# A Fourier attention stage in which VectorE's order within a batch is rotated and the cross products run on GpSimd

### What is the reference?

```python
def _L2_attn_ref(x, Wq, Wk, Wv):        # applied to layernorm(x), x is 16 x 256 x 128
    EPS = 1e-08
    D = x.shape[-1]
    q = jnp.einsum('bsd,ed->bse', x, Wq)
    k = jnp.einsum('bsd,ed->bse', x, Wk)
    v = jnp.einsum('bsd,ed->bse', x, Wv)
    fk = jnp.fft.rfft(k, axis=-1)
    fk = fk / (jnp.abs(fk) + EPS)
    fq = jnp.fft.rfft(q, axis=-1)
    fq = fq / (jnp.abs(fq) + EPS)
    fv = jnp.fft.rfft(v, axis=-1)
    fkv = jnp.cumsum(fk * fv, axis=-2)
    values_hat = jnp.fft.irfft(fkv * jnp.conj(fq), n=D, axis=-1)
    return x + values_hat
...
    x = x + _L2_attn_ref(_layernorm(x, axis=-1), L2_attn_Wq, L2_attn_Wk, L2_attn_Wv)
```

### What does the change do?

VectorE's step now begins with the next batch's division and products; then it adds the back-transformed result of the batch before to x, multiplies sums and queries of this batch (straight only), adds the squares of the batch after the next, and forms the real part of the product. GpSimd forms the imaginary part: two products and a subtraction. total and qT have two buffers. ScalarE copies the sums at the end of its step instead of at its beginning. TensorE's step is turned queries, projection (three batches ahead instead of two), running sums, back transform. The projection reads the normalised tokens where they lie, and GpSimd's copy to xcur is gone. One more step at the end (drain=1) finishes the last batch.

```diff
--- before.py
+++ after.py
@@ -1369,7 +1369,6 @@
     F2 = 2 * FREQS
     with ExitStack() as ctx:
         sem, sb, begin = stage(nc, m, ctx, "fft")
-        xcur = sb("xcur", [P, 2, SEQ])
         kqv = sb("kqv", [P, 2, 2, 3 * F2])
         square = sb("square", [P, 2, 2 * F2])
         power = sb("power", [P, 2, 2, FREQS])
@@ -1378,22 +1377,23 @@
         prod = sb("prod", [P, 2, F2])
         cross = sb("cross", [P, 2, 2, FREQS])
         kv = sb("kv", [P, 2, 2, F2])
-        qT = sb("qT", [FREQS, 2, SEQ])
-        total = sb("total", [FREQS, 2, SEQ])
+        qT = sb("qT", [FREQS, 2, 2, SEQ])
+        total = sb("total", [FREQS, 2, 2, SEQ])
         straight = sb("straight", [FREQS, 2, SEQ])
         across = sb("across", [FREQS, 2, SEQ])
         final = sb("final", [FREQS, 2, SEQ])
         pb = lambda n: ctx.enter_context(nc.psum_tensor(f"fft_{n}", [P, 512], F32))
         psP, psQ, psC, psX = [pb("psP0"), pb("psP1")], pb("psQ"), pb("psC"), pb("psX")
-        tokens_ready, projected, kqv_ready, dve_step, power_ready, size_ready = (
-            sem("tokens_ready"), sem("projected"), sem("kqv_ready"), sem("dve_step"), sem("power_ready"), sem("size_ready"))
+        projected, kqv_ready, dve_step, power_ready, size_ready = (
+            sem("projected"), sem("kqv_ready"), sem("dve_step"), sem("power_ready"), sem("size_ready"))
         unit_ready, kv_ready, q_turned, qT_ready, total_ready, total_copied, final_ready, out_ready, x_updated = (
             sem("unit_ready"), sem("kv_ready"), sem("q_turned"), sem("qT_ready"), sem("total_ready"), sem("total_copied"),
             sem("final_ready"), sem("out_ready"), sem("x_updated"))
         pool_passed, across_ready, stats_done = sem("pool_passed"), sem("across_ready"), sem("stats_done")
+        across_step, straight_ready = sem("across_step"), sem("straight_ready")
         norm = Norm(m, sem, sb, [pb("turned0"), pb("turned1")], add_to_x=True)
         block = begin()
-        plan = Plan(jobs=BATCHES, weights=1, unroll=2, first=BATCHES, rounds=0, drain=0)
+        plan = Plan(jobs=BATCHES, weights=1, unroll=2, first=BATCHES, rounds=0, drain=1)
         K, Q, V = (slice(i * F2, (i + 1) * F2) for i in range(3))
 
         def halves(a):
@@ -1403,12 +1403,16 @@
         @block.gpsimd
         def _(pool):
             def step(s):
-                if s.has(3):
-                    if s.known(3, 2):
-                        wait_alone(pool, projected, s.n(1, 1, 1), pool_passed)
-                    if s.batch(3) % 2 == 0:
-                        wait_alone(pool, norm.xT_written, s.batch(3) // 2 + 1, pool_passed)
-                    pool.tensor_copy(xcur[:, s.parity(3), :], m.xT16[:, s.batch(3), :]).then_inc(tokens_ready, 1)
+                if s.has(0):
+                    c = s.parity(0)
+                    wait_alone(pool, total_copied, s.n(0, 1, 1), pool_passed)
+                    wait_alone(pool, qT_ready, s.n(0, 1, 1), pool_passed)
+                    if s.known(0, 1):
+                        wait_alone(pool, out_ready, s.n(0), pool_passed)
+                    pool.tensor_tensor(across[:, 0, :], total[:, c, 1, :], qT[:, c, 0, :], ALU.mult).then_inc(across_step, 1)
+                    pool.tensor_tensor(across[:, 1, :], total[:, c, 0, :], qT[:, c, 1, :], ALU.mult).then_inc(across_step, 1)
+                    wait_alone(pool, across_step, s.n(0, 2, 2), pool_passed)
+                    pool.tensor_tensor(final[:, 1, :], across[:, 0, :], across[:, 1, :], ALU.subtract).then_inc(across_ready, 1)
 
             pipeline(pool, plan, step)
 
@@ -1417,34 +1421,6 @@
             def step(s):
                 if s.has(4) and s.at % 2 == 0:
                     norm.turn(pe, s.at // 2 + 2)
-                if s.has(0):
-                    a = s.parity(0)
-                    pe.wait_ge(kv_ready, s.n(0, 1, 1))
-                    if s.known(0, 1):
-                        pe.wait_ge(total_copied, s.n(0))
-
-                    for i in range(2):
-                        f = slice(i * FREQS, (i + 1) * FREQS)
-                        o = psC[0:FREQS, i * SEQ:(i + 1) * SEQ]
-                        pe.matmul(o, kv[:, a, 0, f], m.upto[:, :], start=True, stop=False, skip_group_check=True)
-                        mm = pe.matmul(o[:, P:SEQ], kv[:, a, 1, f], m.upto[:, 0:P], start=False, stop=True, skip_group_check=True)
-                    mm.then_inc(total_ready, 1)
-                if s.has(2):
-                    c = s.parity(2)
-                    pe.wait_ge(tokens_ready, s.n(2, 1, 1))
-                    if s.known(2, 1):
-                        pe.wait_ge(kqv_ready, s.n(2))
-                    for t in range(2):
-                        mm = pe.matmul(psP[t][:, 0:3 * F2], xcur[:, c, t * P:(t + 1) * P], w.kqv[:, :], start=True, stop=True)
-                    mm.then_inc(projected, 1)
-                if s.has(0):
-                    pe.wait_ge(final_ready, s.n(0, 1, 1))
-                    if s.known(0, 1):
-                        pe.wait_ge(x_updated, s.n(0))
-                    for t in range(2):
-                        for i in range(2):
-                            mm = pe.matmul(psX[:, t * D:(t + 1) * D], final[:, i, t * P:(t + 1) * P], w.back[:, i, :], start=(i == 0), stop=(i == 1))
-                    mm.then_inc(out_ready, 1)
                 if s.has(1):
                     c = s.parity(1)
                     pe.wait_ge(unit_ready, s.n(1, 1, 1))
@@ -1455,6 +1431,34 @@
                             mm = pe.transpose(psQ[0:FREQS, i * SEQ + t * P:i * SEQ + (t + 1) * P],
                                               kqv[:, c, t, F2 + i * FREQS:F2 + (i + 1) * FREQS], m.identity[:, :])
                     mm.then_inc(q_turned, 1)
+                if s.has(3):
+                    norm.wait(pe, s.batch(3) // 2)
+                    if s.known(3, 1):
+                        pe.wait_ge(kqv_ready, s.n(3))
+                    for t in range(2):
+                        mm = pe.matmul(psP[t][:, 0:3 * F2], m.xT16[:, s.batch(3), t * P:(t + 1) * P], w.kqv[:, :], start=True, stop=True)
+                    mm.then_inc(projected, 1)
+                if s.has(1):
+                    a = s.parity(1)
+                    pe.wait_ge(kv_ready, s.n(1, 1, 1))
+                    if s.known(1, 1):
+                        pe.wait_ge(total_copied, s.n(1))
+
+                    for i in range(2):
+                        f = slice(i * FREQS, (i + 1) * FREQS)
+                        o = psC[0:FREQS, i * SEQ:(i + 1) * SEQ]
+                        pe.matmul(o, kv[:, a, 0, f], m.upto[:, :], start=True, stop=False, skip_group_check=True)
+                        mm = pe.matmul(o[:, P:SEQ], kv[:, a, 1, f], m.upto[:, 0:P], start=False, stop=True, skip_group_check=True)
+                    mm.then_inc(total_ready, 1)
+                if s.has(0):
+                    pe.wait_ge(final_ready, s.n(0, 1, 1))
+                    pe.wait_ge(across_ready, s.n(0, 1, 1))
+                    if s.known(0, 1):
+                        pe.wait_ge(x_updated, s.n(0))
+                    for t in range(2):
+                        for i in range(2):
+                            mm = pe.matmul(psX[:, t * D:(t + 1) * D], final[:, i, t * P:(t + 1) * P], w.back[:, i, :], start=(i == 0), stop=(i == 1))
+                    mm.then_inc(out_ready, 1)
 
             pipeline(pe, plan, step)
 
@@ -1465,11 +1469,6 @@
                     norm.root(act)
                 if s.has(4) and s.at % 2 == 0:
                     norm.keep(act, s.at // 2 + 2)
-                if s.has(0):
-                    act.wait_ge(total_ready, s.n(0, 1, 1))
-                    if s.known(0, 1):
-                        act.wait_ge(final_ready, s.n(0))
-                    act.activation(total[:, :, :], psC[0:FREQS, :], ACT.Copy).then_inc(total_copied, 1)
                 if s.has(1):
                     act.wait_ge(power_ready, s.n(1, 1, 1))
                     act.activation(size[:, :, :, :], power[:, :, :, :], ACT.Sqrt).then_inc(size_ready, 1)
@@ -1485,10 +1484,14 @@
                         k = act.activation(kqv[:, c, t, :], psP[t][:, 0:3 * F2], ACT.Copy)
                     k.then_inc(kqv_ready, 1)
                 if s.has(1):
+                    c = s.parity(1)
                     act.wait_ge(q_turned, s.n(1, 1, 1))
-                    if s.known(1, 1):
-                        act.wait_ge(final_ready, s.n(1))
-                    act.activation(qT[:, :, :], psQ[0:FREQS, :], ACT.Copy).then_inc(qT_ready, 1)
+                    if s.known(1, 2):
+                        act.wait_ge(final_ready, s.n(1, 1, -1))
+                        act.wait_ge(across_ready, s.n(1, 1, -1))
+                    act.activation(qT[:, c, :, :].rearrange("f i t -> f (i t)"), psQ[0:FREQS, :], ACT.Copy).then_inc(qT_ready, 1)
+                    act.wait_ge(total_ready, s.n(1, 1, 1))
+                    act.activation(total[:, c, :, :].rearrange("f i t -> f (i t)"), psC[0:FREQS, :], ACT.Copy).then_inc(total_copied, 1)
 
```

(44 more changed lines are left out.)

### What did one profiled run look like?

One profiled execution on the slowest core, in us unless ns is written; L12 is line 12 of the kernel. 1 busy time (PEld: TensorE's weight loads), 2 busy tenths in 40 slices (PEclk: granted clock), 3 DMA queues, 4 the chain that ended last, 5 costly groups with the idle time before them and its releaser, 6 DMA issues. The chain is left out here.

```text
span 2507.8 us, 68915 instructions
## 1 busy us (share of the span) xinstructions
PE 2156.6 (86%) x21611; PEld 1274.2 (51%) x21625; DVE 1853.9 (74%) x4670; ACT 1437.7 (57%) x3623; POOL 683.3 (27%) x1223
## 2 busy tenths in 40 slices
PE   4999999968899896664899999999999968888688
PEld 3777777745355463442445555555555434444344
DVE  6777777765799546773789999999999757775554
ACT  2555555532488623222578888888888826776321
POOL 3111111100344000001334444444444235550111
PEclk9999999989799996776799999999999968999799
DMA  4000000000444000001444444444444213330000
GB/s 155 4 1 1 1 1 1 1 1 1 140 126 131 15 1 1 1 0 43 124 128 126 129 129 128 127 127 127 127 127 127 66 57 110 104 112 29 0 13 22
DMA packets 195098, 167.06 MB, mean 67 GB/s; under 512 B 14998, under 2 KB 173816, under 8 KB 194936
## 3 DMA queue, kind: packets, MB, share of 16 engines
q1 hardware_dynamic: 194936, 165.13, 21.6%
HBM read 85.75 MB, written 77.63 MB: 65 GB/s over the span
## 5 line engine op out<-in xcount | busy, mean ns | idle before, releaser
L767 DVE TENSOR_REDUCE a_rowmax<-a_psS 128x2 f32<-128x512 f32 x1536 | 965.5, 683 | 171.0 <-PE a_psS L566 169.2
L712 ACT ACTIVATE a_probs<-a_psT 128x512 f32<-128x512 f32 x1536 | 818.1, 600 | 241.3 <-PE a_psT L573 240.6
L566 PE MATMUL a_psS<-stackk,stackq 49*128 49x256 bf16 x3072 | 503.8, 282 | 52.8 <-DMA stackq<-a_negmaxT 15.3
L573 PE MATMUL a_psT<-stackq,stackk 51*128 51x256 bf16 x3072 | 480.3, 275 | 3.2 <-ACT a_probs L712 2.9
L618 PE MATMUL a_psO<-a_probs,values 128*32 128x256 f32 x6144 | 414.6, 388 | 2.1 <-ACT a_probs L712 2.1
L566 PEld LDWEIGHTS a_psS<-stackk,stackq 49*128 49x128 bf16 x3072 | 223.1, 96 | 306.3 <-DVE a_rowmax L767 115.1
L1055 ACT ACTIVATE a_probs<-a_psS,a_negmax 128x256 f32<-128x256 f32 x256 | 121.2, 473 | 207.4 <-DVE a_negmax L1079 207.4
L618 PEld LDWEIGHTS a_psO<-a_probs,values 128*32 128x32 f32 x6144 | 161.0, 109 | 147.3 <-issue 54.9
L573 PEld LDWEIGHTS a_psT<-stackq,stackk 51*128 51x128 bf16 x3072 | 219.2, 95 | 25.3 <-ACT a_probs L712 13.4
L836 POOL COPY a_xcur<-xT 128x256 f32 (+1 forms) x96 | 38.2, 397 | 629.2 <-DVE values L775 425.5
L1077 DVE CUSTOM_DVE_ANT_0 a_psS<-a_psS,causal 128x256 f32<-128x256 f32 x256 | 114.5, 447 | 108.3 <-PE a_psS L974 89.9
(11 more groups left out here) (294 smaller groups left out, 3922.9 us busy)
## 6 DMA issues: line engine op xcount, KB each, us to landing
a_scratch<-a_parts SPq DMA_DIRECT2D x192, 192.0 KB, 2.3
stackq<-a_scratch SPq DMA_DIRECT2D x192, 192.0 KB
stackk<-a_scratch SPq DMA_DIRECT2D x192, 192.0 KB
a_scratch<-a_parts SPq DMA_DIRECT2D x192, 128.0 KB, 2.3
a_scratch<-a_parts SPq DMA_DIRECT2D x192, 64.0 KB, 1.9
stackq<-a_negmaxT SPq DMA_DIRECT2D x192, 8.0 KB
out<-x SPq DMA_DIRECT2D x8, 256.0 KB, 2.3
stackk<-mask_dram SPq DMA_DIRECT2D x64, 8.0 KB
```

Source lines behind the costliest of these rows:

```text
L566: return pe.matmul(psS[score_bank(s, u)[0]][:, t * SEQ:(t + 1) * SEQ], stackq[r:r + MAX_ROW, b, pr, t * P:(t + 1) * P], stackk[r:r + MAX_R ...
L573: return pe.matmul(psT[shifted_bank(s, u)[0]][:, t * SEQ:(t + 1) * SEQ], stackk[r:r + ZERO_ROW, b, pr, t * P:(t + 1) * P], stackq[r:r + ZE ...
L712: act.activation(probs[:, h, :], psT[shifted_bank(s, u)[0]][:, :], ACT.Exp, scale=w.exp_scale).then_inc(exp_done, 1)
L767: dve.tensor_reduce(rowmax[:, s.parity(1), u, :], psS[score_bank(s, u)[0]][:, :].rearrange("p (t k) -> p t k", t=2), AX_X, ALU.max).then_i ...
```

### What were the times without the change?

| | |
|---|---|
| time, median of 3 runs | 2509.82 us (2499.91 to 2511.52) |
| the profiled execution's own time | 2509.48 us |
| its span | 2507.8 us |
| busy over the span | PE 86%, PEld 51%, DVE 74%, ACT 57%, POOL 27% |
| TensorE's granted clock, mean over the span | 0.922 of full speed |
| ACT's copies of the running sums, first and last start | 964.8 and 1125.6 us |
| 1018 to 1040 us and 1040 to 1062 us: granted clock | 0.73 in both |

### Did it help?

Change in run time: -0.41%.

The kernel takes 2494.14 us (median of 16 runs, 2486.66 to 2505.39), before 2505.41 us (16 runs): a ratio of 0.9959, 95% interval 0.9947 to 0.9971, about 10.3 us less. The step from one batch to the next became shorter in two places: in the pairs of steps into which a layer norm is woven, and in the last two steps.

The account below looks back on a forecast made before the run. The prediction took VectorE to set the Fourier stage's pace, then a new loop through ScalarE's root: near 9.9 us against 10.9 us a batch, 16 us over 16 batches, some extra for GpSimd. It forecast 2492 us, range 2474 to 2507.

Parts of the forecast that it names:

- VectorE set the pace before: Fourier stage, steady stretch: VectorE, busy 16.3 of about 22 us per two batches, was said to set the pace.
- its wait for the sums would go: Fourier stage: VectorE's 42.3 us wait for ScalarE's copy of the running sums, 2.6 us a batch, was to vanish.
- the cap of about 60 us less: Fourier stage: VectorE alone would allow 7.0 to 7.3 us a batch, about 60 us less in all; not expected.
- a new loop from root to root: Fourier stage: ScalarE copies sums before the next root, which starts VectorE's next step; loop of 9.1 us through TensorE.
- The size of the loop: Fourier stage: 9.1 us, about 2 us more every second step, together near 9.9 us against 10.9 us.
- TensorE's part: In the loop: query transposes, projection and running sums, about 5 of TensorE's 6.7 us a batch.
- VectorE's part: In the loop: VectorE's guard, reciprocal and first unit product, about 2.9 us.
- the way through sum copy and root: In the loop: ScalarE's sum copy and root, 1.2 us.
- The norm: Every second step the root waits behind a norm transpose, about 2 us more, for six or seven steps.
- the clock decides the rest: TensorE in the Fourier stage: its clock, 0.50 or 1.00, sets the loop between about 8.8 and over 11 us.
- the good case: TensorE's work as one dense block at full clock: loop about 8.8 us, 33 us less.
- the bad case: TensorE's block wholly at 1.2 GHz after each pause: loop 11.5 us, kernel 2518 us; slower had chance 0.07.

### Why the gain is small, and what was right and wrong in the forecast

**The cause.** The change took 20.9 us of products off VectorE and made its wait of 42.3 us for the sums vanish, but the kernel gained only 10.3 us (ratio 0.9959, 0.9947 to 0.9971) and the stage 8.3 us. Another loop sets the pace now. ScalarE takes its instructions in order, and in both kernels the root stands behind the copy of the running sums. Before, VectorE had the products of sums and queries to do meanwhile; now its step begins with the division by that root, and TensorE's projection has moved ahead of the sums. So each step is root, VectorE 2.8 us, TensorE's transposes, projection and sums 6.1 us, sum copy, root: 9.84 us, and VectorE waits 46.9 us in all for roots. With that root alone moved ahead of the sum copy the wait fell to 0.5 us, the stage from 179.4 to 147.5 us and the kernel to 2466.5 us (0.9849 of before). That is the main cause of the outcome, shown by taking it away. Inside the loop the low clock of TensorE is worth 2.8 us a step: with the order left as it is and TensorE kept at full clock the stage took 147.5 us as well. The two causes overlap, since the granted clock rose from 0.67 to 0.88 with the early root too.

**Where the gain came from.** In the old order VectorE's multiplications, division and key-value products stood on its loop, and where a layer norm was woven in, the normalising as well, because TensorE's transposes of it come ahead of the sums. In the timeline of the kernel before:

```profile
1049.84 1.10 DVE L296 TENSOR_SCALAR fft_xn<-x,fft_small 128x128 f32<-128x128 f32 x4
...
1050.99 1.12 PE L310 MATMUL fft_turned<-identity,fft_xn 128*128 128x128 f32 x4 [2.03 <-DVE fft_xn L296]
...
1051.90 1.06 PE L1429 MATMUL fft_psC<-upto,fft_kv 128*65 128x256 f32 x2
```

A pair of steps with a norm took 22.3 us (sum copies at 1041.96 and 1064.30), and a step without one 9.7 us in the mean of the last four. In the new order the normalising falls into the time in which VectorE waits: a pair takes 20.5 us, but a step without the transposes still 9.84 us in the middle of the stage. The last two steps, in which no projection is left, take 8.33 and 8.75 us. The drain took 2.3 us back, the fill 0.4 us.

**The two halves don't add.** With only the cross products moved to GpSimd and the old order kept, the ratio was 0.9955 (0.9938 to 0.9972). With only the rotation, the double buffers and the tokens in place, and the cross products back on VectorE, it was 0.9949 (0.9931 to 0.9967). Both together: 0.9959. Each half ends at 20.5 us for a pair of steps. The rotation takes VectorE's later work off the loop, and then shortening that work is worth nothing: putting it back only cut the wait for the root from 46.9 to 29.8 us.

Point by point:

- That VectorE set the pace before: right in part. It stood still 42.3 us for the sums, so the pace was that of a loop through VectorE's work and TensorE's sums; taking the cross products off VectorE in the old order shortened the stage by 12.0 us. That its wait for the sums would go: right; the 42.3 us ahead of the products are 0.0 after.
- That the cap of about 60 us less would not be reached, since a new loop from root to root forms through ScalarE's order: right, and shown by taking the root ahead of the sum copy (wait for the root 46.9 to 0.5 us).
- The size of the loop, forecast as 9.1 us plus about 2 us in every second step, 9.9 us in the mean: the measured mean is 9.99 us, but that is luck in part, for mis-sized terms cancelled. TensorE's part was put at about 5 us, out of its 6.7 us a batch before; it measures 6.11 us, because behind its pause of 2.88 us it starts at 1.2 GHz and the whole projection (2.80 us against 1.48 us at full clock) now lies in that part. VectorE's part was 2.80 us for 2.9, the way through sum copy and root 0.93 us for 1.2. The norm adds 0.81 us to a step (10.65 against 9.84 us), not 2: the root comes 1.34 us later behind the sum copy, but TensorE's part is 0.39 us shorter (5.72 us) and VectorE's 0.14 us shorter. A pair in the middle makes 10.25 us a step, and the two short steps at the end bring the mean down to 9.99.
- The size of the gain, 16 us in the sum and 18 in the predicted time of 2492 us against 2509.8: too large; 10.3 us was measured. The terms that were mis-sized: the step before was taken as 10.9 us, where the sum copies of before, 964.8 to 1125.6 us, give 10.72 us over 15 steps, and the drain of one more step (2.3 us) was put at nothing. (10.72 - 9.99) x 15 - 2.3 - 0.4 gives the stage's 8.3 us.
- The predicted time itself, 2492 us against the measured 2494.14: closer than its parts. It started from 2509.8 us, the median of three runs, where 16 runs of the kernel before give 2505.41, and took off 18 us, where the medians differ by 11.3; the two errors cancel.
- The chances: faster by more than 0.5% had 0.62, within 0.5% had 0.31. The measured 0.41% lies in the second, with an interval that just reaches beyond its edge (0.29% to 0.53%).
- That the clock decides the rest, with one dense block of TensorE's work at full clock as the good case (8.8 us a step) and one at half clock as the bad one (over 11 us): the clock's weight was right, and it was heavier than forecast. The change did join TensorE's transposes, projection and sums into one block, but the granted clock from 1000 to 1040 us fell from 0.75 to 0.67, and the block ran at 0.50 up to the last part of the sums, behind the pause of 2.88 us. So the condition of the bad case, the block at 1.2 GHz behind each pause, came nearly true, but not its price of 11 to 11.5 us a step: at that clock TensorE's part is 6.11 us, and with the norm every second time the step is 10.25 us. With six matmuls into an unused bank in the pause, the clock stood at 1.00, TensorE's part was 3.30 us, and the kernel took 2460.5 us (0.9822 of before). The step then was 7.91 us, below the 8.8 us forecast for a full clock.
- That GpSimd's work beside VectorE costs something: small here, as most of it falls into VectorE's wait or beside the reciprocal (1778 ns before and after). In the old order, with the cross products alone moved, it was not small: the real part's sum took 835 ns beside GpSimd's products, 458 ns before.

The Trainium skill, page TensorE: Matmul & The Clock Gate, section What's actually happening, says that the default state is throttled and that activity releases the throttle. The traces agree for the most part: in the middle of the stage the changed kernel has 0.50 behind each of its pauses of 2.88 and 3.63 us, and 1.00 throughout when they were filled. With the early root one pause of 3.61 us ended at 1.00, and the clock fell to 0.50 only 0.4 us later, in the transposes.

### What carries over to other kernels?

When a wait is removed by reordering, write down the new loop through every engine's program order before counting the gain: an engine that is mostly idle (here ScalarE, busy 12.4 of 40 us) can tie the next step to this one. Put the instruction that releases the next step's first work ahead of any copy whose reader comes late. And moving work off an engine pays only while that engine's work is on the loop; look at its idle time in the profile after each half of a change, not only at the end.

### What did the runs show of the hardware?

- A pause of TensorE of about 3 us per step also costs behind it: 2.80 us instead of 1.48 us for the same four projection matmuls. Six extra fp32 matmuls of 256 columns per step, 2.76 us of work in the pause, made the stage 31.9 us shorter.
- GpSimd and VectorE lengthen each other in some pairs of operations: GpSimd's product of 65x256 elements takes 0.72 us beside VectorE's reciprocal and 0.93 to 1.10 us beside its product and sum; VectorE's sum goes from 0.42 to 0.83 us. With the root taken early, where GpSimd's second product falls on it, the norm's add of 128x512 takes 1132 ns in the mean, 692 ns in the changed kernel, while the reciprocal stays at 1778 ns. The Trainium skill, page SBUF — State Buffer, section Who interferes with whom, says that a VectorE `tensor_tensor` with both inputs in SBUF contends with GpSimd's reads. The traces agree for the products, sums and adds named here; the records of both engines overlap, so they don't show one of them standing still for the whole of the other.
